# Interleaving GpSimd's steps of different tiles, and shortening the lags, in the second phase of an attention and gated feed-forward block

## The chip, the cores and the metric

The kernel runs on one core of one Trainium2 chip. The metric is the device time of one execution in microseconds. Three runs of the kernel before took 2084.85, 2086.85 and 2088.97 us; the median is 2086.85. One more execution was profiled.

## The reference

The input x is (4, 2048, 512) in float32. Two blocks follow each other, each with a layer norm before and after it and a residual:

```python
x = x + layernorm(attention(layernorm(x)))      # relu(q), relu(k), relu(v), causal softmax, relu(y Wo + bo)
x = x + layernorm(ffn(layernorm(x)))

# ffn, for h = layernorm(x), rows of 512
score_out = softmax(bottleneck_so(h));  score_in = softmax(bottleneck_si(h))
out_branch = (h @ weight)      masked to the 32 largest of score_out, times their scores
in_branch  = (h masked to the 32 largest of score_in, times their scores) @ weight
return out_branch + in_branch + bias
# bottleneck: sum of 4 neighbours times conv_w + b -> batch norm over all 8192 rows -> gelu -> linear 128 -> 512
```

The batch norm needs the means of all rows, so the feed-forward part can't start before the attention part has ended for every row.

## The kernel before

The 8192 rows are 64 tiles of 128 (TS = 64, LAST = 63). The first phase does the attention for all tiles and leaves the residual x1, the normed rows h2 and the convolved rows in HBM scratch. The second phase, from about 1400 us on, does the feed-forward part, one tile per round of a software pipeline. All engines run their instructions strictly in the order written; semaphores tie them together. The order is written out by hand, one loop over i for each engine. Matrices are split in high and low float16 halves, so one product of 128x512 by 512x512 is 12 matmuls, and its input is transposed by TensorE and split by ScalarE (`half`).

What each engine does with tile k in the second phase:

- TensorE: `logits(k)` one round ahead, the transposes of h2, the product F (`expand(F_BANK)`, all of h times weight) at round k+1, the transposes of the gated rows xs at round k+1, the product I (`expand(I_BANK)`, xs times weight) at round k+2. These stand in one queue: within a round logits, transposes of h2, F, transposes of xs, I.
- VectorE, `top(k)`: it takes the 32 largest of both scores by four rounds of an eight-largest search (MAX8, L1373, and L1357 on the next tile's logits) and a removal (MATCH_REPLACE8, L1369), for s = 0 (OUT) and 1 (IN). The last removal writes `rest`; `reciprocal` (L1381) makes 1/denominator of both scores. Both use the tiles `rden` and `den`.
- ScalarE: the exponentials of the next tile (L981, L984), the scaled F into `zz` (`full`, L997), the halves (L989), the scaled I into `t_in` (L1054), the sum and the sum of squares of the finished row z (`moments`, L1005 to L1010), the normed row `zn` (`normal`, L1031), and once in four tiles the gelu of a group (L969), for which it loads another function table and then loads the exponential's again.
- GpSimd: `select_in(k)` is sel = ex - rest (L1576) and xs = sel * h2 (L1581); `select_out(k)` is sel (L1586) and zz = zz * sel (L1590); `combine(k)` is zz + t_in (L1597) and + bias (L1599); `scale(k)` is the variance, its power -1/2 and the offset (L1604, L1607, L1609), on 128x1 each; `finish(k)` adds x1 to zn (L1616).
- SP's queue issues all DMAs: h2 two rounds ahead, x1, and the store of tile i - LAG_OUT.

The lags say how many rounds behind a step comes: `LAG_IN, LAG_Z, LAG_STAT, LAG_NORM, LAG_OUT = 2, 3, 4, 5, 6`. GpSimd's loop (L1618) in round i is select_in(i-1), select_out(i-1), combine(i-3), scale(i-5), finish(i-6). ScalarE does moments(i-4) and normal(i-5).

The loop runs to i = 62. The rest is written out by hand for each engine: tile 63's last removals, selects and products are done by VectorE (`remove_last`, `select_last`, L1446, L1456), which also adds bias and second branch of tiles 61 to 63 (`add_bias`, L1411; `add_in`, L1417); tile 60's adds, `combine(LAST-3)`, are on GpSimd, and ScalarE's `moments(LAST-3)` stand ahead of its split of tile 63's gated rows. TensorE's last product follows that split; then come statistics, the power, the norm, the residual and the store.

Of the kernel before, what the change touches and what calls it, by code (L numbers as in the profile page):

```python
# [19 lines left out]
F32 = mybir.dt.float32  # L20
# [128 lines left out]
def layer_block(nc, x, wqkvo, bqkv, bo, ffw, ffb, linw, linb, convw, chan, ident, negid, mask, out):  # L149
    ctx = ExitStack()  # L150
    with ctx:
# [26 lines left out]
        expo = keep("expo", [P, 8], F32)  # L178

# [45 lines left out]
        with ExitStack() as bctx:  # L225
# [38 lines left out]
            den = sc("den", [P, 2, 2], F32)  # L264
            rden = sc("rden", [P, 4, 2], F32)
# [3 lines left out]
            zvar = sc("zvar", [P, 1], F32)  # L269
            zsc = sc("zsc", [P, 2, 2], F32)  # L270
# [103 lines left out]
        LAG_IN, LAG_Z, LAG_STAT, LAG_NORM, LAG_OUT = 2, 3, 4, 5, 6  # L374
# [70 lines left out]
        with nc.Block() as block:  # L445

            @block.sync
            def _(sp):
# [151 lines left out]
                store(LAST - 5)  # L600
# [231 lines left out]
            def _(act):  # L832
# [140 lines left out]
                def exponentials(n):  # L973
# [4 lines left out]
                    for s in range(2):  # L978
# [6 lines left out]
                                             accum_out=den[:, n % 2, s:s + 1]).then_inc(ex_ok.sem, 1)  # L985
# [6 lines left out]
                def full(k):  # L992

                    act.wait_ge(full_ps.sem, full_ps.at(k))
                    act.wait_ge(rden_ok.sem, rden_ok.at(k))
                    need(act, zn_ok, k - 8)
                    nc.scalar.activation(zz[:, k % 8, :], F_BANK, ACT.Copy, scale=rden[:, k % 4, OUT:OUT + 1]) \  # L997
                        .then_inc(tf_ok.sem, 1)
# [14 lines left out]
                def moments_last(k):  # L1013

                    z = zz[:, k % 8, :]
                    act.wait_ge(sum_last.sem, sum_last.at(1))
# [9 lines left out]
                def normal(k):  # L1026

                    act.wait_ge(zsc_ok.sem, zsc_ok.at(k))
                    if k < TS - 5:
                        need(act, out_st[k % 2], k // 2 - 1)  # L1030
                    nc.scalar.activation(zn_of(k), zz[:, k % 8, :], ACT.Identity, bias=zsc[:, k % 2, 1:2],  # L1031
                                         scale=zsc[:, k % 2, 0:1]).then_inc(zn_ok.sem, 1)
# [6 lines left out]
                for i in range(LAST):  # L1039
# [41 lines left out]
            def _(dve):  # L1081
# [277 lines left out]
                def top(n):  # L1359
# [21 lines left out]
                    nc.vector.reciprocal(rden[:, n % 4, :], den[:, n % 2, :]).then_inc(rden_ok.sem, 1)  # L1381
# [31 lines left out]
                def add_in(k, bank, after):  # L1413

                    dve.wait_ge(in_ps.sem, in_ps.at(k))
                    dve.wait_ge(sum_last.sem, after)
                    nc.vector.scalar_tensor_tensor(zz[:, k % 8, :], bank, rden[:, k % 4, IN:IN + 1], zz[:, k % 8, :],  # L1417
# [38 lines left out]
                nc.vector.scalar_tensor_tensor(zz[:, k % 8, :], F_BANK, rden[:, k % 4, OUT:OUT + 1],  # L1456
# [3 lines left out]
                dve.wait_ge(sum_last.sem, sum_last.at(2))  # L1460
                add_bias(LAST)
                add_in(LAST - 1, L_BANK[1], 4)
                moments_of(0, 6)
                add_in(LAST, L_BANK[0], 5)
                moments_of(1, 7)
# [9 lines left out]
            def _(pool):  # L1475
# [3 lines left out]
                nc.gpsimd.memset(csum[:], 0.0).then_inc(setup_pool, 1)  # L1479

# [47 lines left out]
                pool.wait_ge(setup_pool, 4)  # L1528
# [43 lines left out]
                def select_in(k):  # L1572

                    pool.wait_ge(top_ok.sem, top_ok.at(TOP_STEPS * (k + 1) - 1))
                    need(pool, xs_ok, k - 2)
                    nc.gpsimd.tensor_tensor(sel[:, k % 2, IN, :], ex[:, k % 4, IN, :], rest[:, k % 2, IN, :], ALU.subtract) \  # L1576
                        .then_inc(sel_ok.sem, 1)
                    pool.wait_ge(sel_ok.sem, sel_ok.at(2 * k))
# [4 lines left out]
                def select_out(k):  # L1583

                    need(pool, t1_ok, k - 2)
                    nc.gpsimd.tensor_tensor(sel[:, k % 2, OUT, :], ex[:, k % 4, OUT, :], rest[:, k % 2, OUT, :], ALU.subtract) \  # L1586
                        .then_inc(sel_ok.sem, 1)
# [4 lines left out]
                def combine(k):  # L1592

                    z = zz[:, k % 8, :]
                    pool.wait_ge(tin_ok.sem, tin_ok.at(k))
                    pool.wait_ge(t1_ok.sem, t1_ok.at(k))
                    nc.gpsimd.tensor_tensor(z, z, t_in[:, k % 2, :], ALU.add).then_inc(z0_ok.sem, 1)  # L1597
                    pool.wait_ge(z0_ok.sem, z0_ok.at(k))
                    nc.gpsimd.tensor_tensor(z, z, ffb_b[:], ALU.add).then_inc(z_ok.sem, 1)  # L1599

                def scale(k):

                    wait_apart(pool, zsq_ok, zsq_ok.at(k))
                    nc.gpsimd.tensor_scalar(zvar[:], zsq[:, k % 2:k % 2 + 1], 1.0 / D, EPS * FF_SCALE * FF_SCALE, ALU.mult,  # L1604
                                            ALU.add).then_inc(zvar_ok.sem, 1)
                    pool.wait_ge(zvar_ok.sem, zvar_ok.at(k))
                    nc.gpsimd.tensor_tensor(zsc[:, k % 2, 0:1], zvar[:], expo[:, 0:1], ALU.pow).then_inc(zrs_ok.sem, 1)  # L1607
                    pool.wait_ge(zrs_ok.sem, zrs_ok.at(k))
                    nc.gpsimd.tensor_tensor(zsc[:, k % 2, 1:2], zneg[:, k % 4:k % 4 + 1], zsc[:, k % 2, 0:1], ALU.mult) \  # L1609
# [85 lines left out]
```

## Time and profile before

| | |
|---|---|
| median of three runs | 2086.85 us |
| profiled execution, its own time | 2083.91 us |
| its span on the core | 2082.1 us |
| busy over the span | TensorE 2008.6 us, VectorE 1529.4, ScalarE 1104.9, GpSimd 1096.3 |
| busy in 1450 to 2050 us | TensorE 566.14 us, VectorE 599.30, ScalarE 504.14, GpSimd 565.75 |
| mean granted clock of TensorE | 0.992 |

The span is from the first to the last instruction of the core; the profiled execution's own time holds what lies around it too. Times in the rows below are microseconds from the span's start. Durations of GpSimd are rough, and consecutive instructions may overlap by a few hundredths, so starts are the better measure. PE is TensorE, DVE VectorE, ACT ScalarE and POOL GpSimd; L1576 is line 1576 of the kernel.

### The profile page before, as it was taken

What the parts mean: (1) busy time and instruction counts of PE and PEld (TensorE: products, weight loads), DVE (VectorE), ACT (ScalarE), POOL (GpSimd) and SP (SyncE); (2) the same over time, 40 slices, a digit from 0 to 9 for tenths busy, and PEclk for the clock granted to TensorE, in tenths of its full rate; (3) what the DMA queues carried; (4) which work ended last, traced back from release to release, by engine and by line L of the source; (5) the groups of instructions that cost most, each with busy time, mean ns of one, the idle gap of its engine ahead of it and who ended that gap; (6) DMA issues with size and microseconds to landing.
All of it is one profiled execution on the core that took longest, in us unless ns stands there. A gap on an engine that the chain in (4) does not pass through costs nothing. (4 is left out here: it accounts for less than half of the span.)

```text
span 2082.1 us, 30834 instructions
## 1 busy us (share of the span) xinstructions
PE 2008.6 (96%) x9402; PEld 940.9 (45%) x9402; DVE 1529.4 (73%) x3344; ACT 1104.9 (53%) x2270; POOL 1096.3 (53%) x1302
## 2 busy tenths in 40 slices
PE   8999999999999999999999999988999999999997
PEld 4444444444444444444444444443444444444443
DVE  6676554677645568655557764578999999999998
ACT  5444333254333344442334433325888888888886
POOL 2243322363332254423234431324899999999998
PEclk9999999999999999999999999989999999999999
DMA  5344343354242424434334332451222222222322
GB/s 184 79 91 106 75 96 73 103 115 117 69 107 65 110 69 117 104 83 99 76 95 111 93 87 60 115 152 41 69 94 98 86 87 97 87 90 93 102 77 71
DMA packets 301593, 194.85 MB, mean 94 GB/s; under 512 B 223858, under 2 KB 241394, under 8 KB 301428
## 3 DMA queue, kind: packets, MB, share of 16 engines
q1 hardware_dynamic: 301428, 192.88, 34.8%
q8 instruction: 75, 1.23, 0.2%
q14 instruction: 90, 0.74, 0.1%
HBM read 82.69 MB, written 58.72 MB: 68 GB/s over the span
## 5 line engine op out<-in xcount | busy, mean ns | idle before, releaser
L616 PE MATMUL psum<-hT,w_hi 128*128 128x512 f16 (+1 forms) x1544 | 458.4, 379 | 0.0
L616 PE MATMUL psum<-kT,qT 128*128 128x512 f16 (+3 forms) x1920 | 363.4, 347 | 1.5 <-DVE kT L1112 1.5
L616 PE MATMUL psum<-v,pT 128*128 128x512 f16 x1632 | 362.5, 379 | 0.6 <-DMA pT<-phl 0.6
L616 PE MATMUL psum<-hT,w_lo 128*128 128x512 f16 (+1 forms) x772 | 292.3, 379 | 0.0
L616 PEld LDWEIGHTS psum<-kT,qT 128*128 128x128 f16 x1920 | 180.9, 98 | 184.3 <-issue 2.9
L868 ACT ACTIVATE sS<-sS,nm 128x128 f32<-128x128 f32 (+7 forms) x64 | 76.9, 1202 | 348.0 <-DVE nm L1149 347.8
L857 ACT ACTIVATE raw<-psum,bqkv_s 128x512 f32<-128x512 f32 x192 | 131.2, 683 | 218.8 <-PE psum L616 216.8
L616 PEld LDWEIGHTS psum<-v,pT 128*128 128x128 f16 x1632 | 159.7, 98 | 193.0 <-issue 1.1
L1373 DVE MAX8 c<-cut 128x8 f32<-128x512 f32 x384 | 244.2, 676 | 0.0
L616 PEld LDWEIGHTS psum<-hT,w_hi 128*128 128x128 f16 x1544 | 151.5, 98 | 176.1 <-DVE w_lo L1086 0.2
L1498 POOL TENSOR_SCALAR ve<-mv 128x1 f32<-128x1 f32 x64 | 21.9, 342 | 347.1 <-DVE mv L1175 346.2
L616 PE MATMUL psum<-fw,xsT 128*128 128x512 f16 x768 | 177.8, 381 | 0.7 <-ACT xsT L989 0.7
L616 PE MATMUL psum<-fw,h2T 128*128 128x512 f16 x768 | 177.3, 381 | 0.0
L1369 DVE MATCH_REPLACE8 cut<-c,cut 128x512 f32<-128x512 f32 x256 | 170.8, 673 | 0.0
L1508 POOL TENSOR_TENSOR xr<-ob,xr 128x512 f32<-128x512 f32 x64 | 81.2, 1268 | 163.1 <-ACT ob L887 163.1
L616 PE MATMUL psum<-w_hi,vT 128*128 128x512 f16 x512 | 158.2, 379 | 0.0
L1140 DVE TENSOR_SCALAR_CACHE_REDUCE sS<-psum 128x512 f32<-128x512 f32 x96 | 66.0, 690 | 116.5 <-PE psum L616 115.4
L758 PE MATMUL psum<-lw,xa 128*128 128x512 f32 x256 | 146.9, 656 | 0.0
L1485 POOL TENSOR_SCALAR ve<-mv 128x4 f32<-128x4 f32 (+1 forms) x19 | 5.7, 301 | 227.4 <-DVE mv L1100 227.4
L1112 DVE TENSOR_TENSOR qT<-raw,qT 128x512 f16<-128x512 f32 x64 | 46.9, 734 | 102.4 <-ACT qT L858 102.4
L1117 DVE SCALAR_TENSOR_TENSOR v<-psum,v 128x512 f16<-128x512 f32 x64 | 44.0, 687 | 102.0 <-ACT v L863 102.0
L616 PEld LDWEIGHTS psum<-hT,w_lo 128*128 128x128 f16 x772 | 75.8, 98 | 90.4
(159 smaller groups left out, 3819.1 us busy)
## 6 DMA issues: line engine op xcount, KB each, us to landing
xg<-x SPq DMA_DIRECT2D x64, 256.0 KB, 5.3
xr<-x SPq DMA_DIRECT2D x64, 256.0 KB, 2.9
x_scratch<-xr SPq DMA_DIRECT2D x64, 256.0 KB, 2.1
h_scratch<-hb SPq DMA_DIRECT2D x64, 256.0 KB, 3.0
h<-h_scratch SPq DMA_DIRECT2D x64, 256.0 KB, 2.7
x<-x_scratch SPq DMA_DIRECT2D x64, 256.0 KB, 2.9
out<-zn SPq DMA_DIRECT2D x59, 256.0 KB, 2.0
xc_scratch<-dsq SPq DMA_DIRECT2D x64, 128.0 KB, 2.0
```

Source lines behind the costliest of these rows:

```text
L616: mm = nc.tensor.matmul(outp, stat(a), mov(c), start=(n == 0 and k == 0), stop=(n == total - 1 and k == 2))
L758: nc.tensor.matmul(L_BANK[s], xa[:, slot, j, s, :], lw[:, s, :], start=False, stop=True).then_inc(lg_ps.sem, 1)
L857: nc.scalar.activation(raw[:, n % 2, :], bank, ACT.Relu, bias=bias, scale=QKV_DOWN)
L868: nc.scalar.activation(sS[:, T % 2, 0:w], sS[:, T % 2, 0:w], ACT.Exp, bias=nm[:, T % 3:T % 3 + 1], accum_out=ssum[:, T % 3:T % 3 + 1]).the ...
L1112: nc.vector.tensor_tensor(dst[:, 1], raw[:, n % 2, :], dst[:, 0], ALU.subtract).then_inc(vqk_lo.sem, 1)
L1117: nc.vector.scalar_tensor_tensor(v[:, 1, T % TILES, :], m_bank(("vo", g, j)), V_DOWN, v[:, 0, T % TILES, :], ALU.mult, ALU.subtract).then_ ...
L1140: nc.vector.tensor_scalar(dst, src, S_SCALE, None, ALU.mult, ALU.max, accum_out=pm[:, T % 3, j:j + 1]).then_inc(s_ev.sem, 1)
L1369: nc.vector.match_replace(dst, eight, src, 0.0).then_inc(top_ok.sem, 1)
L1373: nc.vector.max(dst, src).then_inc(top_ok.sem, 1)
L1485: nc.gpsimd.tensor_scalar(ve1[:, j:j + count], mv1[:, g % 2, j:j + count, 1], EPS, W_SCALE ** -2, ALU.add, ALU.mult) \
L1498: nc.gpsimd.tensor_scalar(ve2[:], m[:, 1:2], EPS * O_GAIN * O_GAIN, None, ALU.add).then_inc(ve2_ok.sem, 1)
L1508: nc.gpsimd.tensor_tensor(xr[:, T % 4, :], ob[:, T % 2, :], xr[:, T % 4, :], ALU.add).then_inc(x1_ok.sem, 1)
```

## The change

GpSimd's functions are cut into single operations, and those of different tiles are put between each other, so that hardly any operation follows directly on the one whose result it needs. The bias is added at round k+1, ahead of the second branch, which is added at round k+2 instead of k+3. LAG_Z is gone; LAG_STAT, LAG_NORM and LAG_OUT are 3, 4 and 5. The denominators, the variance and their powers share the wider tiles `powin` and `powout`; the reciprocals stay where they are. At the end tile 60's adds are now in the loop, tile 61's bias is GpSimd's, and the counts of `sum_last` go down by one. `expo3` is a new tile of constants that the power reads.

```diff
+        expo3 = keep("expo3", [P, 3], F32)
...
-            den = sc("den", [P, 2, 2], F32)
-            rden = sc("rden", [P, 4, 2], F32)
+            powin = sc("powin", [P, 2, 3], F32)
+            powout = sc("powout", [P, 4, 3], F32)
...
-        LAG_IN, LAG_Z, LAG_STAT, LAG_NORM, LAG_OUT = 2, 3, 4, 5, 6
+        LAG_IN, LAG_STAT, LAG_NORM, LAG_OUT = 2, 3, 4, 5
...
-                store(LAST - 5)
                 store(LAST - 4)
...
-                        need(act, z0_ok, k - 2)
-                        nc.scalar.activation(t_in[:, k % 2, :], I_BANK, ACT.Copy, scale=rden[:, k % 4, IN:IN + 1]) \
+                        need(act, z_ok, k - 2)
+                        nc.scalar.activation(t_in[:, k % 2, :], I_BANK, ACT.Copy, scale=powout[:, k % 4, IN:IN + 1]) \
...
-                moments(LAST - 4)
-                normal(LAST - 5)
                 moments(LAST - 3)
+                normal(LAST - 4)
                 half(LAST, xT_ps, XT_BANK, xsT[:, LAST % 2, 0], xT_hi)
                 half(LAST, xm_ps, XT_BANK, xsT[:, LAST % 2, 1], xT_lo)
-                normal(LAST - 4)
                 moments_last(LAST - 2)
...
-                dve.wait_ge(t1_ok.sem, t1_ok.at(LAST - 2))
-                add_bias(LAST - 2)
-                add_in(LAST - 2, I_BANK, 1)
+                dve.wait_ge(z0_ok.sem, z0_ok.at(LAST - 2))
+                dve.wait_ge(rden_ok.sem, rden_ok.at(LAST - 2))
+                add_in(LAST - 2, I_BANK, 0)
...
+                nc.gpsimd.memset(expo3[:, 0:2], -1.0).then_inc(setup_pool, 1)
+                nc.gpsimd.memset(expo3[:, 2:3], -0.5).then_inc(setup_pool, 1)
...
+                def add_offset(k):
+
+                    pool.wait_ge(t1_ok.sem, t1_ok.at(k))
+                    nc.gpsimd.tensor_tensor(zz[:, k % 8, :], zz[:, k % 8, :], ffb_b[:], ALU.add).then_inc(z0_ok.sem, 1)
...
+                def add_in_branch(k):
+
                     pool.wait_ge(tin_ok.sem, tin_ok.at(k))
                     pool.wait_ge(z0_ok.sem, z0_ok.at(k))
+                    nc.gpsimd.tensor_tensor(zz[:, k % 8, :], zz[:, k % 8, :], t_in[:, k % 2, :], ALU.add).then_inc(z_ok.sem, 1)
...
                 for i in range(LAST):
                     if live(i, 1):
-                        select_in(i - 1)
-                        select_out(i - 1)
-                    if live(i, LAG_Z):
-                        combine(i - LAG_Z)
+                        select(i - 1, IN)
                     if live(i, LAG_NORM):
-                        scale(i - LAG_NORM)
+                        variance(i - LAG_NORM)
+                    if live(i, 1):
+                        gate_in(i - 1)
+                    if live(i, LAG_NORM):
+                        powers(i - LAG_NORM)
+                    if live(i, 1):
+                        select(i - 1, OUT)
+                    if live(i, LAG_NORM):
+                        offset_of(i - LAG_NORM)
+                    if live(i, 1):
+                        gate_out(i - 1)
                     if live(i, LAG_OUT):
                         finish(i - LAG_OUT)
+                    if live(i, 1):
+                        add_offset(i - 1)
+                    if live(i, 2):
+                        add_in_branch(i - 2)
...
-                select_in(LAST - 1)
-                scale(LAST - 5)
-                select_out(LAST - 1)
-                combine(LAST - 3)
-                finish(LAST - 6)
-                scale(LAST - 4)
+                select(LAST - 1, IN)
+                variance(LAST - 4)
+                gate_in(LAST - 1)
+                powers(LAST - 4)
+                select(LAST - 1, OUT)
+                offset_of(LAST - 4)
+                gate_out(LAST - 1)
                 finish(LAST - 5)
-                scale(LAST - 3)
+                variance(LAST - 3)
+                powers(LAST - 3)
+                offset_of(LAST - 3)
                 finish(LAST - 4)
                 scale_last(0)
-                scale(LAST - 2)
+                variance(LAST - 2)
+                powers(LAST - 2)
+                offset_of(LAST - 2)
                 scale_last(1)
                 finish(LAST - 3)
```

`select`, `gate_in`, `gate_out`, `variance`, `powers` and `offset_of` hold the operations and waits of the functions that they replace, with `powin`, `powout` and `zbias` for `den`, `rden`, `zvar` and `zsc`.

## Rows read from the trace of the kernel before

**Rows 1.** Waits of GpSimd, 1400 to 2083: total us, times, longest us

```profile
POOL sel L1576 <- DVE rest L1369: 20.2, 3, 16.2
```

**Rows 2.** Timeline of VectorE, its reciprocals: start, us, engine, line, operation

```profile
1458.68 0.15 DVE L1381 RECIPROCAL rden<-den 128x2 f32<-128x2 f32 x1
...
1721.28 0.15 DVE L1381 RECIPROCAL rden<-den 128x2 f32<-128x2 f32 x1
...
2045.92 0.16 DVE L1381 RECIPROCAL rden<-den 128x2 f32<-128x2 f32 x1
```

**Rows 3.** Timeline of GpSimd, one round and the next one's first

```profile
1903.02 1.27 POOL L1576 TENSOR_TENSOR sel<-ex,rest 128x512 f32<-128x512 f32 x1
1904.37 1.27 POOL L1581 TENSOR_TENSOR xs<-sel,h 128x512 f32<-128x512 f32 x1
1905.59 1.27 POOL L1586 TENSOR_TENSOR sel<-ex,rest 128x512 f32<-128x512 f32 x1
...
1909.52 1.27 POOL L1599 TENSOR_TENSOR zz<-zz,ffb_b 128x512 f32<-128x512 f32 x1
1910.88 0.19 POOL L1604 TENSOR_SCALAR zvar<-zsq 128x1 f32<-128x1 f32 x1
1911.15 0.55 POOL L1607 TENSOR_TENSOR zsc<-zvar,expo 128x1 f32<-128x1 f32 x1
...
1911.92 1.27 POOL L1616 TENSOR_TENSOR zn<-zn,x 128x512 f32<-128x512 f32 x1
1913.15 1.27 POOL L1576 TENSOR_TENSOR sel<-ex,rest 128x512 f32<-128x512 f32 x1
```

**Rows 4.** Timelines of VectorE and GpSimd at the loop's last tile

```profile
2050.93 0.68 DVE L1369 MATCH_REPLACE8 rest<-c,cut 128x512 f32<-128x512 f32 x1
...
2055.18 1.27 POOL L1576 TENSOR_TENSOR sel<-ex,rest 128x512 f32<-128x512 f32 x1
```

**Rows 5.** Timelines of VectorE and ScalarE, maxima, exponentials, table load

```profile
1904.03 1.28 DVE L1357 MAX8 m<-psum 128x8 f32<-128x512 f32 x2
...
1908.98 0.67 DVE L1369 MATCH_REPLACE8 rest<-c,cut 128x512 f32<-128x512 f32 x1
...
1907.31 0.30 ACT L977 ACTIVATE nmx<-m 128x1 f32<-128x1 f32 x2
...
1909.28 0.68 ACT L1054 ACTIVATE t_in<-psum,rden 128x512 f32<-128x512 f32 x1
...
1927.98 1.28 ACT L981 ACT_TABLE_LOAD   x1
```

**Rows 6.** Timelines of VectorE, ScalarE, TensorE at the end; granted clock (last column but two)

```profile
2060.84 1.25 DVE L1405 TENSOR_TENSOR sel<-ex,rest 128x512 f32<-128x512 f32 x1
2062.13 1.65 DVE L1446 TENSOR_TENSOR xs<-sel,h 128x512 f32<-128x512 f32 x1
2063.70 1.75 DVE L1411 TENSOR_TENSOR zz<-zz,ffb_b 128x512 f32<-128x512 f32 x1
...
2067.00 0.69 DVE L1405 TENSOR_TENSOR sel<-ex,rest 128x512 f32<-128x512 f32 x1
...
2072.73 0.75 DVE L1417 SCALAR_TENSOR_TENSOR zz<-psum,rden,zz 128x512 f32<-128x512 f32 x1 [0.99 <-PE psum L616]
...
2064.93 0.63 ACT L1005 ACTIVATE junk<-zz 128x512 f32<-128x512 f32 x1 [2.31 <-POOL zz L1599]
...
1915.83 0.66 PE L686 MATMUL psum<-idn,xs 128*128 128x128 f32 x4 [0.65 <-POOL xs L1581]
1916.32 2.75 PE L616 MATMUL psum<-fw,xsT 128*128 128x512 f16 x12
...
2067.28 0.39 PE L762 MATMUL psum<-xsT,nid 128*128 128x512 f16 x1 [2.07 <-ACT xsT L989]
2068.36 4.33 PE L616 MATMUL psum<-fw,xsT 128*128 128x512 f16 x12 [0.69 <-ACT xsT L989]
...
2070.00:2071.00 1.00, 1.00 (x4) 0.38 (x3) 0.97 (x3) 0.86 (x3) 0.92 (x3) 0.50 0.55 205
```

More of the change, by code:

```diff
@@ L268, in layer_block @@
             zsq = sc("zsq", [P, 2], F32)
-            zvar = sc("zvar", [P, 1], F32)
-            zsc = sc("zsc", [P, 2, 2], F32)
+            zbias = sc("zbias", [P, 2], F32)
             zst = sc("zst", [P, 2, 6], F32)
@@ L996, in full @@
                     need(act, zn_ok, k - 8)
-                    nc.scalar.activation(zz[:, k % 8, :], F_BANK, ACT.Copy, scale=rden[:, k % 4, OUT:OUT + 1]) \
+                    nc.scalar.activation(zz[:, k % 8, :], F_BANK, ACT.Copy, scale=powout[:, k % 4, OUT:OUT + 1]) \
                         .then_inc(tf_ok.sem, 1)
@@ L1015, in moments_last @@
                     z = zz[:, k % 8, :]
-                    act.wait_ge(sum_last.sem, sum_last.at(1))
+                    act.wait_ge(sum_last.sem, sum_last.at(0))
                     need(act, zsq_ok, k - 1)
@@ L1030, in normal @@
                         need(act, out_st[k % 2], k // 2 - 1)
-                    nc.scalar.activation(zn_of(k), zz[:, k % 8, :], ACT.Identity, bias=zsc[:, k % 2, 1:2],
-                                         scale=zsc[:, k % 2, 0:1]).then_inc(zn_ok.sem, 1)
+                    nc.scalar.activation(zn_of(k), zz[:, k % 8, :], ACT.Identity, bias=zbias[:, k % 2:k % 2 + 1],
+                                         scale=powout[:, k % 4, 2:3]).then_inc(zn_ok.sem, 1)
                 act.wait_ge(bn_ok_b, 4)
@@ L1380, in top @@
                         remove(2, s, cut[:, s, 1, :], c8[:, s, 0, :], cut[:, s, 0, :])
-                    nc.vector.reciprocal(rden[:, n % 4, :], den[:, n % 2, :]).then_inc(rden_ok.sem, 1)
+                    nc.vector.reciprocal(powout[:, n % 4, 0:2], powin[:, n % 2, 0:2]).then_inc(rden_ok.sem, 1)
                     if n + 1 < TS:
@@ L1415, in add_in @@
                     dve.wait_ge(in_ps.sem, in_ps.at(k))
-                    dve.wait_ge(sum_last.sem, after)
-                    nc.vector.scalar_tensor_tensor(zz[:, k % 8, :], bank, rden[:, k % 4, IN:IN + 1], zz[:, k % 8, :],
+                    if after:
+                        dve.wait_ge(sum_last.sem, after)
+                    nc.vector.scalar_tensor_tensor(zz[:, k % 8, :], bank, powout[:, k % 4, IN:IN + 1], zz[:, k % 8, :],
                                                    ALU.mult, ALU.add).then_inc(sum_last.sem, 1)
@@ L1455, in _ @@
                 dve.wait_ge(zn_ok.sem, zn_ok.at(k - 8))
[L1456 removed]
+                nc.vector.scalar_tensor_tensor(zz[:, k % 8, :], F_BANK, powout[:, k % 4, OUT:OUT + 1],
                                                sel[:, k % 2, OUT, :], ALU.mult, ALU.mult).then_inc(sum_last.sem, 1)
@@ L1459, in _ @@
                 add_bias(LAST - 1)
-                dve.wait_ge(sum_last.sem, sum_last.at(2))
+                dve.wait_ge(sum_last.sem, sum_last.at(1))
                 add_bias(LAST)
[L1462 to L1465, printed above, removed]
+                add_in(LAST - 1, L_BANK[1], 3)
+                moments_of(0, 5)
+                add_in(LAST, L_BANK[0], 4)
+                moments_of(1, 6)
                 normed_out(0)
@@ L1526, in channel_sum @@
                     nc.gpsimd.tensor_tensor(csum[:], csum[:], dsq[:, T % 2], ALU.add).then_inc(csum_ok.sem, 1)
-                pool.wait_ge(setup_pool, 4)
+                pool.wait_ge(setup_pool, 6)
                 for j in range(GROUP):
@@ L1571, in _, with select, gate_in @@
                 pool.wait_ge(fw_lo, C)
[L1572 to L1576, printed above, removed]
+                def select(k, s):
+                    if s == IN:
+                        pool.wait_ge(top_ok.sem, top_ok.at(TOP_STEPS * (k + 1) - 1))
+                        need(pool, xs_ok, k - 2)
+                    else:
+                        need(pool, t1_ok, k - 2)
+                    nc.gpsimd.tensor_tensor(sel[:, k % 2, s, :], ex[:, k % 4, s, :], rest[:, k % 2, s, :], ALU.subtract) \
                         .then_inc(sel_ok.sem, 1)
+                def gate_in(k):
                     pool.wait_ge(sel_ok.sem, sel_ok.at(2 * k))
@@ L1581, in select_in, with gate_out @@
                     nc.gpsimd.tensor_tensor(xs[:, k % 2, :], sel[:, k % 2, IN, :], h2[:, k % 4, :], ALU.mult).then_inc(xs_ok.sem, 1)
[L1583 to L1587, printed above, removed]
+                def gate_out(k):
                     pool.wait_ge(sel_ok.sem, sel_ok.at(2 * k + 1))
```

19 lines of the change are left out of this document (8 added, 11 removed).

## The prediction

> **What bounds the kernel now.** I read the page first, then busy time by stretch, then the waits and the timelines of the second phase, and last the chain of waits through the end. The first phase has the same instructions in both kernels (two small fills at its start apart), so all that matters is after 1400 us.
>
> By busy time the second phase looks bound by VectorE alone, with GpSimd some 6% idle. The waits say otherwise: GpSimd waited for VectorE's last removal only three times, all at the start of the phase [rows 1]. From then on it never had to wait for its input: it is saturated, and what looks idle is the gap between an operation and the next that needs its result. Its timeline shows this [rows 3]. One tile's round is 1903.02 to 1913.15 = 10.13 us. Two operations that don't need each other start 1.22 us apart (1904.37 to 1905.59); where the second needs the first it is 1.35 (1903.02 to 1904.37), and 1905.59 to 1909.52 = 3.93 holds two more such pairs and one free one. In the small train 0.27 lies between variance and power, 0.77 between power and residual add (the offset is in it), and 1.23 from there to the next round.
>
> VectorE's own round comes from its reciprocals [rows 2]. From 1458.68 to 1721.28 are 26 tiles, 10.10 us each: no slip. From 1721.28 to 2045.92 are 32 tiles in 324.64 us, 1.44 us over 32 x 10.10. So GpSimd loses some 0.04 us a tile on VectorE. At the last select of the loop it is behind: the removal that it needs began at 2050.93 and ended 0.67 later, the select began at 2055.18, 3.6 us late [rows 4]. That lateness does two things. In the later groups the gated rows reach TensorE late, ScalarE's exponentials behind a table load [rows 5] come too late for VectorE, and it slips once a group, 8 times some 0.18 us: the 1.44. And the kernel's end starts with GpSimd 3.6 us in arrears.
>
> **The change part by part.**
>
> *GpSimd's order.* It removes one shared gap for nearly every operation. The new round, in its order, by the pitches of rows 3: select 1.22 (1.35 if the helper before the variance costs the gap, as 1909.52 to 1910.88 suggests), variance 0.14 (0.27 less the gap), gate 1.22, power and offset together 0.64 (0.77 less a gap of 0.13), with a select of 1.22 between them, gate 1.22, residual add 1.23, bias 1.22, add of the second branch 1.22: 9.33 to 9.46 us against 10.13. It is now 0.64 to 0.77 under VectorE's 10.10, where it was over. Bounds: 0 if no gap closes, 0.8 if all do; I take 0.7, since 1.22 is the measured pitch of just these operations. This is worth nothing by itself below 10.10; VectorE then sets the round. The gain in the steady part is the slip, 1.44 us, with 0 and 1.44 as ends.
>
> *Two small steps ahead of the gate.* The variance sits between select and gate, so the gated rows come 1.36 + 1.27 instead of 1.35 + 1.27 us after the select began: nothing. The second gate starts 4.44 us after the first select instead of 3.93; it waits for ScalarE's scaled product, and GpSimd being 3.6 us earlier it may now wait there. It has 0.6 us a round to pay with.
>
> *Each lag a tile shorter.* The new wait of weight is in the add of the second branch: it wants the copy that ScalarE makes in this same round, not the one before. Count from the end of the removal, t = 1908.98 + 0.67 = 1909.65 [rows 5]. VectorE's two maxima of the next tile end at 1904.03 + 1.27 + 10.10 = 1915.40; ScalarE takes 1909.28 - 1907.31 = 1.97 us over the exponentials, then 0.68 for the copy: ready at about t + 8.4. GpSimd reaches the add at t + 8.1 (the sum above less the last 1.22), waits 0.3, and starts the next round at t + 9.6. That is before t + 10.10, so it costs nothing; the cover is 0.5 us thin. In one round of four the table load (1.28 us [rows 5]) comes before the copy: GpSimd is then 0.8 late and makes it up in two rounds. Gated rows 0.8 late were harmless before, when they were up to 3.6 late. Queued behind this wait are the next select and gate, for which TensorE's transposes wait. ScalarE's own waits (buffer of the copy free, moments of tile i-3) are on work done a round before. SP's loads and stores move one tile earlier with the residual add; no engine waits for them in the trace. The two more fills, the wider tiles and the changed addresses I put at nothing: the fills lie under the first loads; no row prices an address.
>
> *The end.* Times here are VectorE's of before; the 1.44 comes off besides. The chain ran through GpSimd's add and bias of tile 60, ScalarE's moments (waited 2.31 us, start 2064.93), and only behind them ScalarE's split of the last transposed rows [rows 6]. TensorE had these transposes done at 2067.28 - 2.07 = 2065.21 and idled. The last 12 matmuls began at 2068.36 and took 4.33 us where 12 take 2.75 in the loop (row of 1916.32): the granted clock, full before, was 0.50 from 2070 to 2071, that is 1.2 GHz for 2.4, after that idling [rows 6]. In the new order both adds of tile 60 are done in the loop, so ScalarE is free. What is late next is VectorE: the last select (2060.84) and gate (2062.13) took 1.25 and 1.65 us, while the same operation at 2067.00 took 0.69. GpSimd's big operations ran beside the first two; without arrears it has few left by then. With 0.7 each the gated rows are ready at 62.3 instead of 63.8. TensorE is free by then if 1.7 of the 3.6 us reach it, which I take. Transposes 0.7 (row of 1915.83), split 1.7 (2067.28 to 2068.36 = 1.08 for its second half and hand-overs, and a copy of some 0.6 ahead), so the last product starts at 64.7 and ends at 67.4 (2.75) or 69.0 (4.33). VectorE's other work: from 2062.13 to 2072.73 - 0.99 = 2071.74 are 9.6 us; less one bias add (1.75), less 1.0 and 0.3 of contention, 6.6: ready at 61.6 + 6.6 = 68.2. So the last add starts at 68.2 to 69.0 against 72.73: 3.7 to 4.5 us. GpSimd's train of small steps for tiles 61 and 62, some 2 us from 68.2, gives back 0.3. I take 3.9. If contention stays as it was, the rows come at 63.8 and 2 us are left; that is the lower end, 4.5 the upper.
>
> *The rule on the shared port.* The pair 1.25/1.65 against 0.69 [rows 6] is the trace's sign of contention, while the reciprocal's pitch stays at 10.10 beside a saturated GpSimd. The Trainium skill (SBUF — State Buffer, "Who interferes with whom") says that a VectorE instruction with two SBUF inputs contends with a GpSimd one that reads SBUF, whole instruction against whole instruction, and that issue order decides who waits. By it the tail gain would hang on where GpSimd's residual adds fall, and could shrink to the lower end above; by the row alone it is likelier that they are past. The trace agrees: both slow instructions have two such inputs.
>
> **Sum.** 1.44 + 3.9 = 5.3 us. The profiled execution took 2083.91 us (span 2082.1), so 2078.6 for it. It lies 2.94 below the median 2086.85; off the median the forecast is 2081.5.
>
> **The rivals.**
> (a) The slips go, but the end gives only its lower half (contention stays, or the clock falls earlier so that the last 12 take 4.33 and the split waits): 1.4 + 1 to 2.5, 2083 to 2084.5. For: the clock was already falling, and I have no row of this end with GpSimd early. Against: the moments are plainly out of the way.
> (b) Nothing: GpSimd's gaps stay (the pause belongs to each operation and not to the wait) and it still runs 10.1 us. Then only the end's order helps or not: about 2086. Against: 1.22 beside 1.35 for the same form.
> (c) Slower. The copy's wait closes a ring: select, gate, TensorE's transposes, ScalarE's split, exponentials, copy, add, next select. Place: GpSimd's last step of each round. Its length is about 1.2 + 2.6 + 0.6 + 0.5 + 2.0 + 0.7 = 7.7 us, 9.0 with a table load, and with the gelu and its load in it over 11.5. It decides once the ring cannot recover within four tiles; then each of the 15 groups costs about 1.4 us: 21 us less 3.9, 2104. For: cover of 0.5 us only. Against: 2.4 us of slack in each of the other three rounds.
>
> **Chances.** Forecast 0.52 (its own range 2079.5 to 2083), (a) 0.27, (b) 0.12, (c) 0.09. Range for 8 in 10: 2079 to 2086.8. A change of under 0.2% (4.2 us, so above 2082.7) can't be told from none: faster 0.53, same 0.38, slower 0.09.
>
> **What would show it.** GpSimd's two rounds apart by 10.10, with waits for ScalarE's copy in them; its selects right behind the removals up to the end; reciprocals 10.10 apart to the last tile; the last product starting 3.5 us or more sooner after the last removal. It is wrong if VectorE's reciprocals slip more than 1.4 us in all, if GpSimd's round needs over 10.1, or if ScalarE's last split still waits behind something else.

## The result, and the profile after

| | before | after |
|---|---|---|
| median | 2085.68 us (9 runs, 2082.26 to 2088.97) | 2081.55 us (9 runs, 2079.77 to 2083.06) |
| profiled execution, its own time | 2083.91 us | 2080.04 us |
| its span | 2082.1 us | 2078.3 us |

The ratio is 0.998, with a 95% interval of 0.997 to 0.9989, and the medians lie 4.1 us apart. The interval doesn't reach 1, so this is a gain, but a small one: by 2% the two count as the same, and 0.2% (4.2 us) is just the size under which the prediction said that a change can't be told from none.

Cut into pieces, the two profiled executions differ by more than their spans. Times are in us; "first search" is the start of VectorE's first MAX8 of the second phase, "last reciprocal" that of tile 63. "Slips" are what a stretch of VectorE's reciprocals takes beyond 10.10 us for each round.

| | before | after | difference |
|---|---|---|---|
| first search | 1410.28 | 1412.08 | +1.80 |
| slips of the reciprocals up to 1460 | 0.76 | 0.00 | -0.76 |
| slips after 1460 | 1.45 | 0.00 | -1.45 |
| last reciprocal to the last add (tile 63's second branch) | 16.70 | 12.80 | -3.90 |
| last add to the end of the span | 9.37 | 9.89 | +0.52 |

The last three rows, -4.8 us, are put down to the change, though the size of the slips after 1460 differs between traces of one loop as well: e3 below, whose loop is that of the kernel before, has 0.41 us of them. The first two differ from run to run, whatever the kernel, as the section on the start of the phase shows.

VectorE's reciprocals after, which answer to [rows 2] (start, duration, engine, line, operation):

```profile
1459.71 0.15 DVE L1378 RECIPROCAL powout<-powin 128x2 f32<-128x2 f32 x1
...
1722.31 0.15 DVE L1378 RECIPROCAL powout<-powin 128x2 f32<-128x2 f32 x1
...
2055.61 0.15 DVE L1378 RECIPROCAL powout<-powin 128x2 f32<-128x2 f32 x1
```

From 1459.71 to 2055.61 are 59 tiles in 595.90 us: 10.10 each, to the end. The 1.44 us of slip are gone.

GpSimd's round after, which answers to [rows 3]: one full round, then the add of the second branch in a round with a table load on ScalarE:

```profile
1910.54 1.28 POOL L1579 TENSOR_TENSOR sel<-ex,rest 128x512 f32<-128x512 f32 x1 [0.38 <-DVE rest L1366]
1911.90 0.19 POOL L1609 TENSOR_SCALAR powin<-zsq 128x1 f32<-128x1 f32 x1
1912.17 1.27 POOL L1587 TENSOR_TENSOR xs<-sel,h 128x512 f32<-128x512 f32 x1
1913.39 0.55 POOL L1615 TENSOR_TENSOR powout<-powin,expo 128x1 f32<-128x1 f32 x1
1913.91 1.27 POOL L1579 TENSOR_TENSOR sel<-ex,rest 128x512 f32<-128x512 f32 x1
1915.13 0.19 POOL L1620 TENSOR_TENSOR zbias<-zneg,powout 128x1 f32<-128x1 f32 x1
1915.28 1.27 POOL L1593 TENSOR_TENSOR zz<-zz,sel 128x512 f32<-128x512 f32 x1
1916.50 1.27 POOL L1627 TENSOR_TENSOR zn<-zn,x 128x512 f32<-128x512 f32 x1
1917.73 1.27 POOL L1598 TENSOR_TENSOR zz<-zz,ffb_b 128x512 f32<-128x512 f32 x1
1918.97 1.28 POOL L1604 TENSOR_TENSOR zz<-zz,t_in 128x512 f32<-128x512 f32 x1
1920.64 1.28 POOL L1579 TENSOR_TENSOR sel<-ex,rest 128x512 f32<-128x512 f32 x1 [0.39 <-DVE rest L1366]
...
1927.84 1.27 POOL L1598 TENSOR_TENSOR zz<-zz,ffb_b 128x512 f32<-128x512 f32 x1
1929.74 1.28 POOL L1604 TENSOR_TENSOR zz<-zz,t_in 128x512 f32<-128x512 f32 x1 [0.64 <-ACT t_in L1053]
```

From select to select it is 10.10 us now, and there is a wait of 0.38 us in it. Without waits the round takes 9.67 us: 8.43 from the select to the last add (1910.54 to 1918.97), and 1.24 from one such operation to the next (e6 below agrees: the round of 10.24 shown there holds 0.57 for its extra product). Its waits between 1500 and 2050 us (total, times, longest), against one row of start-up waits alone in [rows 1]:

```profile
POOL sel L1579 <- DVE rest L1366: 10.6, 28, 0.4
POOL zz L1604 <- ACT t_in L1053: 8.3, 13, 0.6
```

GpSimd now waits for VectorE in 28 rounds. In 13 others, one of four, it waits for ScalarE's copy, the wait that the shorter lag created, by at most 0.6 us; the round behind such a wait is a short one, and the one after that is back in step.

At the loop's last tile removals and select, which answer to [rows 4], are in step:

```profile
2050.53 0.67 DVE L1366 MATCH_REPLACE8 rest<-c,cut 128x512 f32<-128x512 f32 x1
2051.19 0.67 DVE L1366 MATCH_REPLACE8 rest<-c,cut 128x512 f32<-128x512 f32 x1
...
2051.94 1.28 POOL L1579 TENSOR_TENSOR sel<-ex,rest 128x512 f32<-128x512 f32 x1 [0.38 <-DVE rest L1366]
```

The select starts 0.08 us after the second of the two removals ends (2051.19 + 0.67), and had waited for it. The count in top_ok that it waits for takes in both removals, so it is this one that it needs. In the kernel before the same row is

```profile
2051.59 0.68 DVE L1369 MATCH_REPLACE8 rest<-c,cut 128x512 f32<-128x512 f32 x1
```

and ends at 2052.27: the select at 2055.18 was 2.9 us late, not 3.6.

The end on VectorE, which answers to [rows 6]:

```profile
2060.43 1.70 DVE L1402 TENSOR_TENSOR sel<-ex,rest 128x512 f32<-128x512 f32 x1
2062.16 0.69 DVE L1444 TENSOR_TENSOR xs<-sel,h 128x512 f32<-128x512 f32 x1
...
2064.21 0.69 DVE L1402 TENSOR_TENSOR sel<-ex,rest 128x512 f32<-128x512 f32 x1
...
2068.41 0.73 DVE L1415 SCALAR_TENSOR_TENSOR zz<-psum,powout,zz 128x512 f32<-128x512 f32 x1
...
2072.28 1.48 DVE L1430 TENSOR_SCALAR zz<-zz,zmv,zrs 128x512 f32<-128x512 f32 x1 [1.03 <-POOL zrs L1657]
```

The same on ScalarE and TensorE:

```profile
2063.60 0.60 ACT L988 ACTIVATE xsT<-psum 128x512 f16<-128x512 f32 x1 [3.94 <-PE psum L685]
```

```profile
2062.91 0.66 PE L685 MATMUL psum<-idn,xs 128*128 128x128 f32 x4 [1.10 <-DVE xs L1444]
2064.26 0.39 PE L761 MATMUL psum<-xsT,nid 128*128 128x512 f16 x1 [0.69 <-ACT xsT L988]
2065.33 2.76 PE L615 MATMUL psum<-fw,xsT 128*128 128x512 f16 x12 [0.69 <-ACT xsT L988]
```

ScalarE's split waits for the transposes and for nothing else; the last product starts 4.90 us after the select of tile 63 (2060.43 to 2065.33) and not 7.52, and takes 2.76 us and not 4.33. It ends at 2068.1, and the last add starts at 2068.41, when VectorE is through with its own work. GpSimd has two big operations left, and both lie in VectorE's way:

```profile
2060.31 1.27 POOL L1627 TENSOR_TENSOR zz<-zz,x 128x512 f32<-128x512 f32 x1
...
2072.21 1.26 POOL L1627 TENSOR_TENSOR zz<-zz,x 128x512 f32<-128x512 f32 x1
```

The residual add of tile 59 (2060.31) lies beside the select of 1.70 us, and the one of tile 60 (2072.21) beside the last norm of 1.48 us, which takes 0.55 us where no such operation runs (e9 below).

### The profile page after: what moved, and what is told of

Its sections match the earlier page's. It is cut to its first block and busy times, and to the rows that moved or that the text cites. A ratio compares the mean times of both kernels' runs of the same rounds, so it can differ in the third digit from the quotient of the medians.

```text
span 2078.3 us, 30836 instructions
## 1 busy us (share of the span) xinstructions
PE 2008.9 (97%) x9402; PEld 941.8 (45%) x9402; DVE 1524.3 (73%) x3343; ACT 1101.6 (53%) x2270; POOL 1088.0 (52%) x1305
## 5 line engine op out<-in xcount | busy, mean ns | idle before, releaser
L1579 POOL TENSOR_TENSOR sel<-ex,rest 128x512 f32<-128x512 f32 x126 | 160.6, 1274 | 33.7 <-DVE rest L1366 31.9
```

What stands on the lines that cost most here:

```text
L1579: nc.gpsimd.tensor_tensor(sel[:, k % 2, s, :], ex[:, k % 4, s, :], rest[:, k % 2, s, :], ALU.subtract) \
```

## The experiments

All ratios are to runs of the kernel before on the same chip. The changed kernel wasn't timed again beside the experiments, so a difference between it and one of them is less sure than a ratio. The table holds what the one trace of each shows; the start of the phase differs from run to run, so the pieces say more than the span. In e5, e7 and e9 the single gaps between reciprocals scatter from 10.07 to 10.33 us; only their sums are read.

| kernel | ratio to before (95%) | first search | slips to 1460 | slips after | last reciprocal to last add | to the end |
|---|---|---|---|---|---|---|
| before | 1 | 1410.28 | 0.76 | 1.45 | 16.70 | 9.37 |
| after | 0.998 (0.997 to 0.9989) | 1412.08 | 0.00 | 0.00 | 12.80 | 9.89 |
| e1, order alone | 0.9981 (0.9971 to 0.999) | 1410.71 | 4.03 | 0.01 | 12.20 | 9.82 |
| e2, lags alone | 1.0001 (0.9991 to 1.001) | 1412.39 | 0.68 | 0.92 | 16.01 | 9.27 |
| e3, split first | 1.0002 (0.9993 to 1.0011) | 1413.46 | 0.00 | 0.41 | 15.61 | 9.99 |
| e4, less GpSimd | 0.999 (0.9981 to 0.9999) | 1412.05 | 2.36 | 0.03 | 14.09 | 9.93 |
| e5, 0.27 more | 0.998 (0.9971 to 0.999) | 1412.75 | 2.39 | 0.02 | 12.82 | 9.79 |
| e6, 0.57 more | 1.0023 (1.0013 to 1.0032) | 1414.20 | 2.22 | 6.54 | 14.66 | 9.25 |
| e7, residual after gate | 0.9983 (0.9973 to 0.9992) | 1411.46 | 2.34 | 0.03 | 11.80 | 9.84 |
| e8, train reordered | 0.9965 (0.9952 to 0.9978) | 1413.33 | 0.00 | 0.01 | 11.80 | 8.94 |
| e9, train alone | 0.9973 (0.9962 to 0.9983) | 1413.06 | 0.66 | 0.02 | 11.80 | 8.63 |
| e10, no new constants | 0.9975 (0.9964 to 0.9986) | 1413.15 | 2.27 | 0.00 | 12.81 | 9.94 |

### Order or lags

**e1: the new order with the old lags.** The edit, on the changed kernel:

```diff
-        LAG_IN, LAG_STAT, LAG_NORM, LAG_OUT = 2, 3, 4, 5
+        LAG_IN, LAG_Z, LAG_STAT, LAG_NORM, LAG_OUT = 2, 3, 4, 5, 6
...
-                    if live(i, 2):
-                        add_in_branch(i - 2)
+                    if live(i, LAG_Z):
+                        add_in_branch(i - LAG_Z)
```

and the steps at the end as in the kernel before: one more round of moments, norm and residual add, and tile 60's second branch after the loop.

> The new order of GpSimd's steps, with the old lags (3, 4, 5 and 6; second branch added three rounds behind, as before), the changed kernel otherwise. Theory A, the order frees GpSimd and that is the source of all: its round fits in VectorE's 10.10 us, the reciprocals slip by 0 instead of 1.44 us, the selects start right behind the removals (0.4 us, not 3.6), and at the end the adds of tile 60 come about 3 us sooner, so most of the end's gain is there too: 3.5 to 4.5 us under the kernel before, against 4.8 for the changed kernel from VectorE's second tile on. Rival B, the shorter lags give the end's gain: only the slip goes, 1.4 us, and from the last reciprocal to the end it takes 26.1 us as before, not 22.7.

Measured: 2080.9 us, 0.9981 (0.9971 to 0.999), the ratio of the changed kernel. No slip after 1460. The end is even 0.67 us shorter than the changed kernel's, and two rows of VectorE say why:

```profile
2063.10 0.69 DVE L1405 TENSOR_TENSOR sel<-ex,rest 128x512 f32<-128x512 f32 x1
2063.83 0.69 DVE L1447 TENSOR_TENSOR xs<-sel,h 128x512 f32<-128x512 f32 x1
```

Both take 0.69 us: here GpSimd's residual adds happen to miss them. Rival B falls: with the old lags the whole gain is there, and the shorter lags add nothing that these runs can tell.

**e2: the new lags with each tile's steps together.**

```diff
-                    if live(i, 1):
-                        select(i - 1, IN)
-                    if live(i, LAG_NORM):
-                        variance(i - LAG_NORM)
...
+                    if live(i, 1):
+                        select(i - 1, IN)
+                        gate_in(i - 1)
+                        select(i - 1, OUT)
+                        gate_out(i - 1)
+                        add_offset(i - 1)
+                    if live(i, LAG_NORM):
+                        variance(i - LAG_NORM)
+                        powers(i - LAG_NORM)
+                        offset_of(i - LAG_NORM)
```

> The new lags, with each tile's steps on GpSimd together again (select, gate, select, gate, bias; then variance, power, offset; residual; second branch). Theory A: the waits on its own results are back, the round needs 10.1 us, GpSimd saturates and falls behind by some 3 us; the slip of 1.4 us is there again, and of the end's 3.4 us some 1 to 2 are left, as tile 60's adds are still done in the loop: 2 to 3 us slower than the changed kernel. Rival B: the lags give it all; within 0.5 us of the changed kernel.

Measured: 2084.81 us, 1.0001 (0.9991 to 1.001). GpSimd's selects are 10.14 us apart, as before:

```profile
1904.83 1.27 POOL L1579 TENSOR_TENSOR sel<-ex,rest 128x512 f32<-128x512 f32 x1
...
1914.97 1.28 POOL L1579 TENSOR_TENSOR sel<-ex,rest 128x512 f32<-128x512 f32 x1
```

Slips with 0.92 us in all are back, and the end keeps 0.8 of its 3.4 us. Part of that loss is TensorE's clock, which was at 0.66 of full speed from 2061 to 2066 here, so that the first of two products of the same form took 4.44 us and the other 2.75 (the last number but two of the third row is the clock):

```profile
2061.49 4.44 PE L615 MATMUL psum<-fw,h2T 128*128 128x512 f16 x12
2065.77 2.75 PE L615 MATMUL psum<-fw,xsT 128*128 128x512 f16 x12
...
2061.00:2066.00 5.00, 4.73 (x15) 1.85 (x16) 4.75 (x8) 3.14 (x8) 4.75 (x7) 0.66 0.09 37
```

The last product came later by it, and VectorE's last add waited 2.01 us for that product. So this one trace doesn't tell how much of the end the short lags alone would keep, and nothing here shows whether the low clock comes with them or by chance. The loss against the changed kernel, 3.3 us in the medians and 4.4 by the ratios, is over the 2 to 3 expected. Against the kernel before, the lags alone gain nothing that ten runs can tell.

### Throughput, and how thin the cover is

**e4: the kernel before, with GpSimd's bias add cut to one column.**

```diff
-                    nc.gpsimd.tensor_tensor(z, z, ffb_b[:], ALU.add).then_inc(z_ok.sem, 1)
+                    nc.gpsimd.tensor_tensor(z[:, 0:1], z[:, 0:1], ffb_b[:, 0:1], ALU.add).then_inc(z_ok.sem, 1)
```

> The kernel before, with GpSimd's bias add in the loop cut to one column of 512 (the other 511 columns of the bias are left out for tiles 0 to 60): GpSimd's round gets 1.1 us shorter with order and lags as they were. Theory A, it is a matter of GpSimd's throughput and nothing else: no slip (reciprocals 10.10 us apart to the end), selects right behind the removals, the end some 3 us shorter than 26.1: 4 to 4.5 us under the kernel before. Rival B, the order or the lags matter by themselves: the slip goes at most, 1.4 us.

Measured: 2083.72 us, 0.999 (0.9981 to 0.9999), about 2 us. The slips after 1460 are gone with the order and lags as they were, so it is GpSimd's throughput that made them. The end gave 2.05 us and not 3: the old tail has more residual adds on GpSimd, and VectorE's pair of bias adds fell beside one:

```profile
2068.20 2.34 DVE L1411 TENSOR_TENSOR zz<-zz,ffb_b 128x512 f32<-128x512 f32 x2
```

2.34 us for two that take 1.28 in the changed kernel. The expectation of 4 to 4.5 us missed by this. Rival B's 1.4 us isn't excluded by the time, only by the trace, where the end is shorter too. At the end, not being late is one part, and what lies beside VectorE is another.

**e5 and e6: the changed kernel with one more product in GpSimd's round**, of 64 and of 256 columns:

```diff
                         finish(i - LAG_OUT)
+                        pool.wait_ge(setup_pool, 6 + i - LAG_OUT)
+                        nc.gpsimd.tensor_tensor(extra[:], ffb_b[:, 0:256], ffb_b[:, 0:256], ALU.mult).then_inc(setup_pool, 1)
```

> The changed kernel with one more GpSimd operation in each round, a product of 64 columns that nothing uses. GpSimd's round without waits is 9.67 us by the changed kernel's trace (select to next select less the waits); with some 0.27 more it is 9.94, still under VectorE's 10.10. Theory A (GpSimd is off the path as long as its round stays under 10.10): reciprocals 10.10 us apart, no slip, the time of the changed kernel within 0.5 us. Rival D (any work on GpSimd lengthens the path through the copy and the second branch's add): 57 x 0.27 = 15 us slower.

> The same with a product of 256 columns, some 0.62 us from start to start: GpSimd's round is 10.29 us or more. Theory A: it is over VectorE's by 0.2; over 57 rounds GpSimd falls 11 us behind, of which about 3.5 are taken by the slack before VectorE slips, so VectorE's last reciprocal comes 7 to 8 us later and the end is as long as in the kernel before: 8 to 12 us slower than the changed kernel. Rival D: 57 x 0.62 = 35 us slower. Rival E (GpSimd doesn't matter, the lags do): no change.

Measured: e5 2082.24 us, 0.998 (0.9971 to 0.999), no slip after 1460. The waits listed for its GpSimd are for ScalarE's copy alone, 11 times and 0.4 us at most:

```profile
POOL zz L1605 <- ACT t_in L1054: 4.4, 11, 0.4
```

e6 2090.32 us, 1.0023 (1.0013 to 1.0032), 8.8 above the changed kernel, with 6.54 us of slips and an end 1.2 us longer. Its selects, 10.24 us apart in the round shown, are 0.14 over VectorE's round, which makes some 8 us in 57 rounds:

```profile
2015.01 1.28 POOL L1580 TENSOR_TENSOR sel<-ex,rest 128x512 f32<-128x512 f32 x1
...
2025.25 1.28 POOL L1580 TENSOR_TENSOR sel<-ex,rest 128x512 f32<-128x512 f32 x1
```

Theory A holds on both sides of 10.10, and rivals D and E fall: up to that point work on GpSimd is free, beyond it each round pays in full, once the slack is used up.

### The end

**e3: the kernel before, with ScalarE's split ahead of the moments.**

```diff
                 normal(LAST - 5)
-                moments(LAST - 3)
                 half(LAST, xT_ps, XT_BANK, xsT[:, LAST % 2, 0], xT_hi)
                 half(LAST, xm_ps, XT_BANK, xsT[:, LAST % 2, 1], xT_lo)
+                moments(LAST - 3)
```

> The kernel before, with one edit: at the end ScalarE splits tile 63's transposed rows ahead of the moments of tile 60. Theory A: the last product starts about 1.4 us sooner and runs at the full clock (2.75 us for 4.33), so it ends 3 us sooner, but VectorE is ready for it only 1 us sooner than before, so 1.0 us is gained in the time; the other 2.4 of the end's 3.4 come from GpSimd being in time. Rival C: ScalarE's order and TensorE's clock are the whole of the end's gain: 3 us or more.

Measured: 2086.32 us, 1.0002 (0.9993 to 1.0011). The last product ran at the full clock,

```profile
2068.34 2.76 PE L616 MATMUL psum<-fw,xsT 128*128 128x512 f16 x12 [0.69 <-ACT xsT L989]
```

so it ended at 71.1, but VectorE came to the last add at 73.01:

```profile
2062.22 1.24 DVE L1405 TENSOR_TENSOR sel<-ex,rest 128x512 f32<-128x512 f32 x1
2063.49 1.64 DVE L1446 TENSOR_TENSOR xs<-sel,h 128x512 f32<-128x512 f32 x1
2065.06 1.75 DVE L1411 TENSOR_TENSOR zz<-zz,ffb_b 128x512 f32<-128x512 f32 x1
...
2069.75 1.74 DVE L1411 TENSOR_TENSOR zz<-zz,ffb_b 128x512 f32<-128x512 f32 x2
...
2073.01 0.73 DVE L1417 SCALAR_TENSOR_TENSOR zz<-psum,rden,zz 128x512 f32<-128x512 f32 x1
```

1.09 us sooner to the last add, as expected, of which 0.6 is given back behind it: VectorE's last norm waited 1.03 us for the power from GpSimd's small train and not 0.45. Rival C falls: of the end's gain, ScalarE's order and TensorE's clock are worth half a microsecond in this trace (25.6 us from the last reciprocal to the end for 26.07) as long as GpSimd is late, and nothing in the times. VectorE is the bound there, slowed by a GpSimd in arrears (1.24, 1.64 and 1.75 us for operations that take 0.69 alone).

**e7: the residual add of tile 59 waits for the gate.** Then **e9**, and **e8** to split it:

```diff
 e7             offset_of(LAST - 3)
+               pool.wait_ge(xs_last, 1)
                finish(LAST - 4)
 e9, as e7, and
+               finish(LAST - 3)
                scale_last(0)
+               scale_last(1)
                variance(LAST - 2)
                powers(LAST - 2)
                offset_of(LAST - 2)
-               scale_last(1)
-               finish(LAST - 3)
 e8, as e9, with finish(LAST - 3) left at the end
```

> The changed kernel with one wait more at the end: GpSimd's residual add of tile 59 waits until VectorE has gated tile 63's rows, so that it doesn't run beside VectorE's select. Theory F, contention is what the end still pays: the select takes 0.69 us for 1.70, all after it comes 1.0 us sooner, the end from the last reciprocal takes 21.7 us for 22.7. Rival G (TensorE or ScalarE is next in line): under 0.3 us.

> As e7_residual_after_gate, and GpSimd's last train in another order: the residual add of tile 60 first, then variance and power of tiles 62 and 63 together, then those of tile 61. Theory F: VectorE's last norm is not beside a residual add (0.52 us for 1.48) and starts about 1.2 us sooner, tile 61 then ends last; the end takes 20.3 us for 22.7, 2.4 us under the changed kernel and some 6.5 under the kernel before. Rival G: ScalarE's norm of tile 60 is late for the residual add and holds up the powers behind it on GpSimd's queue: no gain over e7_residual_after_gate, or a loss.

> As e9_train_alone, but the residual add of tile 60 stays last on GpSimd; only variance and power of tile 63 come ahead of tile 61's. It splits the 1.2 us by which e9_train_alone's end is shorter than that of e7_residual_after_gate (20.43 against 21.64). Theory H, the order of the small train gives it: the last norm starts as early or earlier, and the residual add then runs beside VectorE's adds of x1 at the very end and holds up one of them: an end of 20.5 to 21. Rival I, the residual add out of VectorE's way gives it: 21.3 or more.

Measured in e7: VectorE's select and gate, and its last norm:

```profile
2062.18 0.69 DVE L1402 TENSOR_TENSOR sel<-ex,rest 128x512 f32<-128x512 f32 x1
2062.91 0.69 DVE L1444 TENSOR_TENSOR xs<-sel,h 128x512 f32<-128x512 f32 x1
...
2073.02 1.48 DVE L1430 TENSOR_SCALAR zz<-zz,zmv,zrs 128x512 f32<-128x512 f32 x1 [1.03 <-POOL zrs L1657]
```

0.69 for 1.70, and 11.80 us to the last add for 12.80: theory F as expected in the trace, 21.64 us from the last reciprocal to the end where 21.7 was put. The times can't tell it (2081.9 us, 0.9983, 0.9973 to 0.9992): runs of one kernel differ by 2 us and more. In e9 the norm takes 0.55 us, but starts 3.31 us after the last add for 3.87 (0.6 sooner, where 1.2 was expected), and tile 61 then waits for its own:

```profile
2072.38 0.55 DVE L1430 TENSOR_SCALAR zz<-zz,zmv,zrs 128x512 f32<-128x512 f32 x1 [0.46 <-POOL zrs L1657]
...
2074.58 0.69 DVE L1469 TENSOR_TENSOR zz<-zz,x 128x512 f32<-128x512 f32 x1 [0.93 <-ACT zz L1030]
```

The end is 20.43 us (20.3 expected); e8's is 20.74. So theory H is right: the order of the small train gives 0.9 of the 1.2 us, the residual add's place 0.3. The norm starts 3.29 us after the last add in e8 as well, and VectorE's last add of x1 there takes 0.88 us beside the residual add. Both are faster than the kernel before: e9 2080.33 us, 0.9973 (0.9962 to 0.9983), and e8 2079.76 us, 0.9965 (0.9952 to 0.9978). Against the changed kernel their medians are 1.2 and 1.8 us lower, but the intervals overlap with its own, so that they beat it rests on the traces' ends, 2.3 and 2.0 us shorter. Between the two the runs can't decide.

### The start of the phase

> The changed kernel without the tile of new constants and its two fills; the power reads the old constants. All tiles of the first phase then lie where they lay before. Theory J (addresses and fills cost nothing): the time of the changed kernel within 1 us, VectorE's first search of the second phase starts somewhere in 1410.3 to 1414.2 us, as in the ten traces so far, with or without that tile. Rival K: the first phase is some 1.8 us longer by it, as the two first traces have it, and this kernel 1.8 us faster than the changed one.

The edit takes out `expo3` and its fills; the power reads `expo`. Measured: 2082.08 us, 0.9975 (0.9964 to 0.9986), with the first search at 1413.15. Rival K falls: these addresses and fills cost nothing that can be seen. Over the twelve traces the first search starts between 1410.28 and 1414.20 us, and the slips up to 1460 are 0 to 4.03 us, with no relation to what was changed. TensorE's granted clock differs there: from 1410 to 1440 us it moves between its two levels in each trace, and the pattern differs. These are 1425 to 1430 us in e1, which has 4.03 us of slips, and in the changed kernel, which has none (the clock is the last number but two):

```profile
1425.00:1430.00 5.00, 5.00 (x10) 1.85 (x10) 4.79 (x12) 0.07 (x1) 3.63 (x3) 0.50 0.22 75
```

```profile
1425.00:1430.00 5.00, 5.00 (x18) 2.32 (x17) 5.00 (x15) 0.60 (x2) 3.77 (x3) 0.70 0.10 21
```

Over the twelve traces, read in stretches of 5 us from 1415 to 1440, the slips go with this. Where the clock was 0.50 to 0.60 from 1425 to 1430 us, the slips are 2.2 to 2.4 us (e4, e5, e6, e7, e10), and 4.03 in e1, where it was 0.50 from 1415 to 1420 as well. Where it was 0.50 only from 1435 to 1440, they are 0.66 to 0.68 (e2, e9). Where it stayed at 0.66 or more, they are 0.00 (after, e3, e8), with one trace outside the pattern, the kernel before, with 0.71 and 0.76 us. That the clock makes these slips is likely from this, but wasn't tested by a run of its own. It is what hides effects of one or two microseconds.

## Where the prediction was right and where not, point by point

- **GpSimd saturated, VectorE's slip of 1.44 us.** Right: no slips after 1460 in the changed kernel, in e1 and in e4 (0.03 us at most); back in e2. How much there is in one run of the kernel before is less sure: 1.45 us in its own trace, 0.41 in e3's. The place was right too. In the kernel before all eight slips fall on VectorE's second removal from the next tile's exponentials, in the rounds with a table load. ScalarE reads out the sum of that exponential until 1931.10, and only behind it the removal starts:

```profile
1930.91 0.19 ACT L984 ACTIVATION_READ_ACCUMULATOR ex<-psum,nmx 128x1 f32 x1
1931.27 0.09 DVE L1369 MATCH_VALUE_LOAD cut<-e,ex 128x8 f32 x1
```

In a round without a slip it follows the removal ahead of it 0.18 us sooner. The round of 10.13 us that the prediction read is one of GpSimd's shorter ones; from 1507.29 to 2055.18 its selects are 10.15 us apart on average.
- **GpSimd's round of 9.33 to 9.46 us.** Mis-sized by 0.2: it takes 9.67. The prediction let the pair of select and variance pass at 1.22 us with 1.35 as an alternative; it is 1.36. And it took 0.14 from variance to gate, where it is 0.27. That the gate needs a result from just two places ahead doesn't explain this: the other select and its gate have the offset between them in the same way, and there the steps are 1.22 and 0.15 us (1913.91, 1915.13, 1915.28), so the gap is hidden whole. The variance brings 0.13 us on either side of it, as it did in the kernel before behind the bias add and ahead of the power (1.36 and 0.27). What is special to it, its form or the extra semaphore count that the kernel makes ahead of it, wasn't tested. The cover is 0.43 us and not 0.64 to 0.77. It was enough, and e6 shows what it would have cost not to be.
- **The wait for ScalarE's copy.** It was to be 0.3 us in every round and more behind a table load. It is there in 13 rounds between 1500 and 2050 us, one of four, 0.6 us at most; the one shown is behind a table load. The step that failed is the anchor: the prediction counted from the end of the first of the two last removals, but the select waits for the second, 0.66 us later, and in an ordinary round the copy is ready before GpSimd comes. The same slip of the reading made the lateness 3.6 us where it was 2.9. Nothing of the wait reaches VectorE. Behind a table load GpSimd was to be 0.8 us late and to need two rounds to make it up; its next select came 0.24 us late (1920.64 to 1930.98 is 10.34), and one round made it up. Rival (c), the closed ring, didn't come (the terms of its length add up to 7.6 us, not 7.7).
- **The end, 3.9 us.** It gave 3.38. To the last add it was 3.90 us, inside the 3.7 to 4.5 foretold; behind that 0.52 was given back where 0.3 was put. Within it one step missed: both select and gate were to take 0.7 us, as GpSimd "has few left by then", and the select took 1.70, since tile 59's residual add started 0.12 us before it. TensorE was free 1.1 us before its rows came, as taken, and kept its full clock. The bias pair, 1.28 us, was faster than put. The Trainium skill (SBUF — State Buffer, "Who interferes with whom") says that a VectorE instruction with two SBUF inputs contends with a GpSimd instruction that reads SBUF, that the port pair which they share is an exclusive lock, and that issue order decides who blocks. The trace agrees: 1.70 is 0.69 and 1.0 more, and the residual add has 1.15 us left when the select starts; e7 moved that add alone and got the 1.0 us. The prediction's reading that the slow operations are those with two such inputs is too narrow: the last norm reads one tile and two values for each row, and took 1.48 us beside GpSimd's residual add, in the kernel before too, and 0.55 us in e9.
- **What ScalarE's order was worth.** The prediction's chain put the moments first among the causes; e3's trace shows them worth 0.5 us as long as GpSimd is late. The sum didn't rest on it, the reading of the chain did: the chain names what came last, and VectorE was 1.0 us behind it.
- **The time.** 2081.5 forecast, 2081.55 measured. That they meet so closely is luck, since the median of before moved from 2086.85 to 2085.68 with more runs. Against that the change gave 4.1 us in the medians and 4.8 in the pieces, where 5.3 was forecast.

## What to carry to other kernels

GpSimd was 94% busy here and never waited for its input: it was saturated. The rest was the pause between an operation and the one that needs its result, and putting another tile's operation between them gave it back without removing any work. When you find such an engine, look from which round time on it is free (here VectorE's 10.10 us) and how thin the cover is. Below that time further order or shorter lags brought nothing in the steady part, and the gain left was at the end. At the end, keep GpSimd's big operations off those of VectorE that read two tiles, and, by the norm's 1.48 against 0.55 us, not off these alone: read from the trace which operations grow beside them.

## What the runs showed of the hardware

In these traces GpSimd starts an operation 1.22 us after the last one of 128x512 if they are independent, and 1.35 us if it needs the last one's result. The offset, one operation of 128x1 between a select and its gate, hides the 0.13 us whole (1.22 and 0.15); the variance in the same place doesn't (1.36 and 0.27), and why is open. In the traces before and after, VectorE's search and removal take 0.66 to 0.70 us each in all rounds, whether GpSimd works beside them or not, while its two-input select took 0.69 alone and 1.09 to 1.71 beside one of GpSimd's big operations, and its norm 0.51 to 0.55 with no such operation beside it and 1.48 with one. At the start of the second phase TensorE's granted clock differs from run to run, and with it, likely by it, VectorE's slips, from 0 to 4.03 us, as much as the whole change.
